# Moving eviction, combinations and snapshots between the slots of a convolution pipeline

## The chip, the cores and the metric

The kernel runs on one core of a Trainium2 chip. A core has TensorE (PE, matmuls, with PEld for its weight loads), VectorE (DVE), ScalarE (ACT), GpSimd (POOL) and SyncE (SP), each with a queue of its own that it works through in order; semaphores hold one engine until another has come far enough. In the main loop POOL and SP only issue transfers. The metric is the time of one execution on the device in microseconds, lower is better.

## The reference

x has the shape (16, 128, 112, 112), the weight (128, 128, 3, 3), all in float32. Each image is normalized over groups of four channels, sparsified so that of every four neighbouring channels the two largest by magnitude stay, convolved with a 3x3 kernel that is sparsified in the same way, and added to x with a bias:

```python
BLOCK, KEEP = 4, 2
def nm_sparsify_last(t):            # of each 4 neighbours, the 2 largest by magnitude stay
    b = t.reshape(-1, BLOCK)
    a = jnp.abs(b)
    topv, _ = jax.lax.top_k(a, KEEP)
    keep = (a >= topv[:, KEEP - 1:KEEP]) & (a != 0.0)
    return jnp.where(keep, b, 0.0).reshape(t.shape)
...
    xs = sparsify_input(x)          # along the channels of NCHW
    ws = sparsify_weight(weight)    # along the input channels of OIHW
    out = jax.lax.conv_general_dilated(xs, ws, window_strides=(1, 1), padding=((1, 1), (1, 1)), ...)
    return out + bias_p[None, :, None, None]
...
def _gn(v, G=32, eps=1e-5):         # normalizes by mean and variance of each image's group of 4 channels
...
    x = x + _L0_conv_ref(_gn(x), L0_conv_weight, L0_conv_bias_p)
```

## The kernel before

The 128 channels are the 128 partitions. An image is cut into seven chunks of 16 rows; the 112 chunks t = 0 to 111 are worked on one per **slot**, s = t mod 7 being the chunk's place in its image b. A chunk has two **quads** of eight rows; a quad's output is made as an even and an odd half (every second row each), which share part of their products. Four bank sets of PSUM are used in turn, one per quad; each has an even bank (index 0) and an odd bank (index 1).

**Preparing a chunk (several slots ahead).** SP loads the chunk in a block layout into one of two buffers `xb` (L277, four transfers). ScalarE takes `Abs` of it with the negated group mean as bias (`absolute`, L380). VectorE finds the second largest of four: `compare` is two instructions on pairs (L647, L648) and two on halves (L653, L655), `threshold` a maximum (L666) and the mask (L668). SP moves the mask into channel layout (L283, four transfers). `sparse` (L674) makes z, ScalarE's `high` (L388) its rounded half, VectorE's `low` (L680) the rest. `combine` forms four sums and differences of rows in v16, a ring of two chunks (L689 to L692).

**Computing a chunk.** TensorE's `product` is L928. For each quad it runs `first_step` (15 matmuls), `second_step` (12) and `last_step` (15, then the **injection** L985, which adds the crossed part to the odd bank and ends the quad). In a slot they come in this order, q being the quad: second(t, 0), first(t, 1), last(t, 0), second(t, 1), first(t+1, 0), last(t, 1). Behind `first_step` ScalarE copies the even bank (`keep_m1`, L397), behind `second_step` again (`keep_both`, L405): these are the snapshots. `last_step` waits for `keep_both`, the injection for VectorE's `cross` (L710), the difference of the two snapshots.

**Finishing a chunk.** ScalarE evicts each odd bank into xs (`evacuate_odd`, L417), then fills it with the residual and the bias for the chunk two ahead (`seed`, L432); `add_bias` (L423) adds the bias to the even rows. VectorE evicts both even banks in one instruction (`residual`, L721). POOL stores the chunk (L354) once `residual` and both `evacuate_odd` are done, waits for the store, and loads the chunk 14 ahead into its place (L358).

**Statistics.** ScalarE sums chunk t+12 and its squares (`add_up`, L443). In the slot s = 1 VectorE makes the channel statistics of the next image (`finish_tuples` L597 on, `channel_stats` L606, `keep_shift` L563); in s = 2 TensorE averages the means over the group behind last(t, 0) (L914), VectorE keeps them (`keep_means`, L611 to L616), TensorE averages the variance at the slot's end (L919), and VectorE keeps it (`keep_var`, L621). In s = 3 comes the root (`keep_scale`). For the first image this is one slot later, in a slot of its own (`late`). `absolute` of an image's first chunk also waits for that image's negated mean, which `keep_means` writes (L612).

What sets the order is the program text: each engine's slot is written out, the first two chunks (`HEAD` = 2) instruction by instruction. SP's slot ties the loads to the masks, in this order: the four moves of chunk t's mask, then the four loads of chunk t+2.

```python
                sp.wait_ge(mask_done, c + 1)
...
                ahead_by = 3 if t < 2 else 2
                if t != 2 and exists(t + ahead_by):
                    fi, fp, fk = ahead(i, p, s, ahead_by)
                    buf = xb_use(fi, fp, fk)[0]
                    load_block(2 * fi + fp, fk, xb[:, buf, :, :], xb_loaded[buf])
```

## Time and profile before

| what | value |
|---|---|
| median of 3 runs | 1907.03 us (1906.21 to 1907.13) |
| the profiled execution | 1906.77 us |
| its span in the trace | 1905.0 us |
| busy, share of the span: TensorE | 97% |
| VectorE | 94% |
| ScalarE | 73% |
| mean granted clock of TensorE | 0.996 |
| moved by the transfers | 336.4 MB, mean 177 GB/s |

The span is what the trace covers, from the first to the last instruction; 1.8 us lie around it. A timeline row gives start, duration, engine and line, and in brackets the engine's idle time before it with what ended it. Neighbours on VectorE and ScalarE start 0.08 to 0.1 us closer than their durations say, since the end of one overlaps the start of the next.

### The profile page before, as it was taken

The numbers are of one execution on the slowest core, as the hardware profiler recorded it, in microseconds if no ns is written. First come the engines' busy times: TensorE is split into PE (matmuls) and PEld (weight loads), VectorE is DVE, ScalarE is ACT, GpSimd is POOL, SyncE is SP. The second block draws the span as 40 slices with busy tenths as digits, with TensorE's granted clock in tenths as the row PEclk, the third lists the DMA queues.
The fourth block names the chain that finished last, engine by engine and source line by source line (L and its number), as shares of the span: only waits on it lengthen the run. The fifth ranks groups of instructions, "written<-read, shape, count | busy, mean of one in ns | idle before, by whom it ended". The sixth has DMA issues, their size and how long they took to land.

```text
span 1905.0 us, 25503 instructions
## 1 busy us (share of the span) xinstructions
PE 1842.2 (97%) x9727; PEld 952.7 (50%) x9727; DVE 1791.7 (94%) x1993; ACT 1393.7 (73%) x1689; POOL 123.0 (6%) x242
## 2 busy tenths in 40 slices
PE   1979999999999999999999999999999999999999
PEld 0435455555555555555555555555555555555554
DVE  8999999999999999999999999999999999999982
ACT  6877777777778777777777778777777777775542
POOL 1000000000000000000000000000000000000000
PEclk9989999999999999999999999999999999999999
DMA  7545555555555545555555555555555555553311
GB/s 274 189 151 200 173 190 188 169 189 179 189 179 186 190 170 190 183 187 187 174 189 173 191 184 182 191 172 190 178 187 186 181 189 169 189 170 125 131 74 78
DMA packets 162202, 336.40 MB, mean 177 GB/s; under 512 B 75744, under 2 KB 133216, under 8 KB 162080
## 3 DMA queue, kind: packets, MB, share of 16 engines
q0 software_dynamic: 32192, 205.08, 29.2%
q1 hardware_dynamic: 129888, 129.69, 22.6%
q8 instruction: 77, 1.26, 0.3%
q14 instruction: 45, 0.37, 0.1%
HBM read 206.24 MB, written 102.76 MB: 162 GB/s over the span
## 4 chain that ended last, share of the span: by engine, by line
PE 94%; DVE 2%; ACT 1%; issue 1%; DMA 1%; SPq 0%; POOL 0%; ACTq 0%; DVEq 0%; POOLq 0%
PE banks L928 91%; PE banks L985 2%; DMA xs<-x 1%; ACT junk L443 0%; DVE x L680 0%; ACT x L388 0%; DMA xb<-x 0%; SPq L277 0%; ACT xb L380 0%; DVE v L703 0%; DVE v L704 0%; DVE tmp L647 0%; DVE tmp L648 0%; DVE v L705 0%; POOL xs L322 0%
## 5 line engine op out<-in xcount | busy, mean ns | idle before, releaser
L928 PE MATMUL banks<-x,w_hi 128*128 128x444 f16 (+3 forms) x4032 | 834.5, 352 | 0.0
L928 PE MATMUL banks<-v,w_sum 128*128 128x444 f16 (+1 forms) x2688 | 585.0, 354 | 12.9 <-issue 10.2
L928 PEld LDWEIGHTS banks<-x,w_hi 128*128 128x128 f16 x4032 | 395.4, 98 | 367.7 <-issue 2.7
L443 ACT ACTIVATE junk<-xs,shift 128x1792 f16<-128x1792 f32 x216 | 384.2, 1779 | 43.5 <-DVE shift L565 35.6
L928 PEld LDWEIGHTS banks<-v,w_sum 128*128 128x128 f16 x2688 | 263.7, 99 | 256.2 <-issue 14.3
L417 ACT ACTIVATE xs<-banks,w_pow 128x448 f32<-128x448 f32 x224 | 139.9, 625 | 269.9 <-PE banks L985 269.8
L928 PE MATMUL banks<-v,w_lo 128*128 128x444 f16 (+1 forms) x1344 | 328.3, 353 | 2.8 <-ACT m L405 2.8
L928 PE MATMUL banks<-v,w_hi 128*128 128x444 f16 (+1 forms) x1344 | 328.6, 354 | 0.0
L680 DVE SCALAR_TENSOR_TENSOR x<-z,params,x 128x1792 f16<-128x1792 f32 x112 | 233.2, 2082 | 19.7 <-ACT x L388 19.5
L674 DVE SCALAR_TENSOR_TENSOR z<-xs,params,mask_c 128x1792 f32<-128x1792 f32 x112 | 232.8, 2078 | 0.0
L668 DVE TENSOR_TENSOR mask_b<-xb,tmp 128x1792 uint8<-128x1792 f32 x111 | 224.8, 2025 | 3.8
L397 ACT ACTIVATE m<-banks 128x448 f16<-128x448 f32 x224 | 121.4, 542 | 144.5 <-PE banks L928 144.5
L388 ACT ACTIVATE x<-z,params 128x1792 f16<-128x1792 f32 x112 | 199.8, 1784 | 32.2 <-DVE z L674 32.0
L380 ACT ACTIVATE xb<-xb,params 128x1792 f32<-128x1792 f32 x111 | 197.1, 1776 | 3.9 <-DVE params L612 3.3
L928 PEld LDWEIGHTS banks<-v,w_lo 128*128 128x128 f16 x1344 | 131.6, 98 | 126.2 <-ACT m L405 3.7
L928 PEld LDWEIGHTS banks<-v,w_hi 128*128 128x128 f16 x1344 | 131.8, 98 | 123.4 <-issue 0.7
L432 ACT ACTIVATE banks<-xs,seed_bias,w_pow 128x448 f32<-128x448 f32 x224 | 163.0, 728 | 7.3
L354 POOL DMA_DIRECT2D out<-xs x111 | 59.6, 537 | 1327.7 <-DVE xs L721 1317.0
L689 DVE TENSOR_TENSOR v<-x 128x1792 f16<-128x1792 f16 x108 | 118.0, 1092 | 25.5 <-PE banks L985 20.3
L721 DVE SCALAR_TENSOR_TENSOR xs<-banks,w_pow,xs 128x896 f32<-128x896 f32 x111 | 127.1, 1145 | 6.0 <-PE banks L985 6.0
L647 DVE TENSOR_TENSOR tmp<-xb 128x896 f32<-128x896 f32 x111 | 120.4, 1085 | 0.1
L648 DVE TENSOR_TENSOR tmp<-xb 128x896 f32<-128x896 f32 x111 | 120.4, 1085 | 0.0
(90 smaller groups left out, 1224.8 us busy)
## 6 DMA issues: line engine op xcount, KB each, us to landing
xs<-x POOLq DMA_DIRECT2D x112, 896.0 KB, 4.8
xb<-x SPq DMA_DIRECT2D x444, 224.0 KB, 3.3
out<-xs POOLq DMA_DIRECT2D x111, 896.0 KB, 3.8
mask_c<-mask_b SPq DMA_DIRECT2D x448, 56.0 KB, 1.9
xs<-x SPq DMA_DIRECT2D x4, 224.0 KB, 4.0
v<-weight SPq DMA_DIRECT2D x1, 576.0 KB, 3.6
out<-xs POOLq DMA_DIRECT2D x1, 448.0 KB, 2.8
out<-xs SPq DMA_DIRECT2D x1, 448.0 KB, 2.5
```

Of the source, the lines that this page charges most:

```text
L380: nc.scalar.activation(blk, blk, ACT.Abs, bias=params[:, p, 1:2], scale=1.0).then_inc(abs_done, 1)
L388: nc.scalar.activation(rows(0, k), z[:, :], ACT.Copy, scale=params[:, p, 2:3]).then_inc(hi_done, 1)
L397: nc.scalar.activation(m16[:, q, :], banks[:, bank_set(p, s, q), 0, 0:TPIX], ACT.Copy, scale=2 * MSCALE).then_inc(m1_kept, 1)
L417: nc.scalar.activation(rows_of(p, s, 1)[:, q * QP:(q + 1) * QP, :], odd_bank(p, s, q), ACT.Copy, scale=w_pow[:, 3:4]).then_inc(odd_done, 1)
L432: nc.scalar.activation(odd_bank(p, s, q), rows_of(p, s, 1)[:, q * QP:(q + 1) * QP, :], ACT.Identity, bias=seed_bias[:, 0:1], scale=w_pow[: ...
L443: nc.scalar.activation(junk[:, :], xs[:, p, pix(k)], ACT.Square if square else ACT.Identity, bias=shift[:, 0:1], scale=1.0, accum_out=sums ...
L647: V.tensor_tensor(tmp[:, 0:2, :], blk[:, 0:2, :], blk[:, 2:4, :], ALU.min).then_inc(pair_min, 1)
L668: V.tensor_tensor(mask_b[:, :, :], blk, tmp[:, 1:2, :].to_broadcast([P, BLOCK, QPIX]), ALU.is_ge).then_inc(mask_done, 1)
L674: V.scalar_tensor_tensor(out=z[:, :], in0=xs[:, p, pix(k)], scalar=params[:, p, 0:1], in1=mask_c[:, :], op0=ALU.subtract, op1=ALU.mult).th ...
L680: V.scalar_tensor_tensor(out=rows(1, k), in0=z[:, :], scalar=params[:, p, 2:3], in1=rows(0, k), op0=ALU.mult, op1=ALU.subtract).then_inc(l ...
L721: V.scalar_tensor_tensor(out=rows_e, in0=e_banks, scalar=w_pow[:, 3:4], in1=rows_e, op0=ALU.mult, op1=ALU.add).then_inc(even_done, 1)
L928: return nc.tensor.matmul(dst[:, :, u:v], w, src[:, :, u + dx:v + dx], start=start, stop=stop, skip_group_check=True)
```

## The change

VectorE's slot now begins with the eviction of the chunk before (`residual(t - 1)`). `combine` is split in two: `combine_inner` and `combine_outer` make chunk t+1's v16 around `cross(t, 0)`, in slot t; before, all four instructions stood at the end of slot t-1, ahead of the eviction. `cross(t, 1)` moves ahead of `threshold`, `keep_var` ahead of `low`; the statistics end the slot. ScalarE takes the eviction and the seed of the second odd bank in the next slot, behind that slot's first snapshot; `add_bias` and `absolute` move ahead of the eviction of the first bank, `high` ahead of `keep_m1(t+1, 0)`. TensorE's variance product goes ahead of last(t, 1). The code of slots 0 and 1, and SP's and POOL's, is unchanged.

```diff
+        def before(p, s):
+
+            m = CHUNKS * p + s - 1
+            return m // CHUNKS % 2, m % CHUNKS
...
                 sums_now = [(c // 2 // CHUNKS, c // CHUNKS % 2, c % CHUNKS, sums_before(c // CHUNKS, c % CHUNKS))
                             for c in summed_now]
                 keep_both(t, p, s, 0)
+                if t > HEAD:
+                    evacuate_odd(t - 1, *before(p, s), 1)
+                    if exists(t + 1):
+                        ni, nq, nk = ahead(i, p, s, 1)
+                        seed(t + 1, nq, nk, 1)
                 if t == HEAD:
                     second_sum(4, True)
                 keep_m1(t, p, s, 1)
@@ -522,34 +532,35 @@
                     second_sum(5, True)
                 if s == use_at(b) and exists(t + CHUNKS):
                     square_root(b + 1)
-                for fi, fp, fk, before in sums_now[0:1]:
-                    add_up(fi, fp, fk, False, before)
+                for fi, fp, fk, before_sum in sums_now[0:1]:
+                    add_up(fi, fp, fk, False, before_sum)
+                if exists(t + 2):
+                    add_bias(t + 2, *ahead(i, p, s, 2))
+                late = b == 0 and s == 3
+                if exists(t + 5) and t != 2 and not late:
+                    absolute(t + 5, *ahead(i, p, s, 5))
                 evacuate_odd(t, p, s, 0)
                 if exists(t + 2):
                     ni, nq, nk = ahead(i, p, s, 2)
                     seed(t + 2, nq, nk, 0)
-                    add_bias(t + 2, ni, nq, nk)
-                late = b == 0 and s == 3
                 if late:
                     high(t + 3, *ahead(i, p, s, 3))
                     absolute(t + 4, *ahead(i, p, s, 4))
                 keep_both(t, p, s, 1)
+                if exists(t + 3) and not late:
+                    high(t + 3, *ahead(i, p, s, 3))
                 if exists(t + 1):
                     ni, nq, nk = ahead(i, p, s, 1)
                     keep_m1(t + 1, nq, nk, 0)
-                if exists(t + 3) and not late:
-                    high(t + 3, *ahead(i, p, s, 3))
-                if exists(t + 5) and t != 2:
+                if late:
                     absolute(t + 5, *ahead(i, p, s, 5))
-                for fi, fp, fk, before in sums_now[0:1]:
-                    add_up(fi, fp, fk, True, before + 1)
-                for fi, fp, fk, before in sums_now[1:]:
-                    add_up(fi, fp, fk, False, before)
-                    add_up(fi, fp, fk, True, before + 1)
-                evacuate_odd(t, p, s, 1)
-                if exists(t + 2):
-                    ni, nq, nk = ahead(i, p, s, 2)
-                    seed(t + 2, nq, nk, 1)
+                for fi, fp, fk, before_sum in sums_now[0:1]:
+                    add_up(fi, fp, fk, True, before_sum + 1)
+                for fi, fp, fk, before_sum in sums_now[1:]:
+                    add_up(fi, fp, fk, False, before_sum)
+                    add_up(fi, fp, fk, True, before_sum + 1)
+                if t == LAST:
+                    evacuate_odd(t, p, s, 1)
 
             slots(slot, HEAD)
 
...
                 V.scalar_tensor_tensor(out=rows(1, k), in0=z[:, :], scalar=params[:, p, 2:3], in1=rows(0, k),
                                        op0=ALU.mult, op1=ALU.subtract).then_inc(lo_done, 1)
 
-            def combine(c, i, p, k, lows):
-
+            def transform(c, p, k):
+
+                ring = (p * CHUNKS + k) % 2
+                d = [x16[:, :, k * CROWS + n:k * CROWS + n + CROWS - 1:2, :] for n in range(4)]
+                return v16[:, ring], d
+
+            def combine_inner(c, i, p, k, lows):
 
                 dve.wait_ge(lo_done, lows)
-                ring = (p * CHUNKS + k) % 2
-                d0, d1, d2, d3 = (x16[:, :, k * CROWS + n:k * CROWS + n + CROWS - 1:2, :] for n in range(4))
-                V.tensor_tensor(v16[:, ring, 0], d0, d2, ALU.subtract)
-                V.tensor_tensor(v16[:, ring, 1], d1, d2, ALU.add)
-                V.tensor_tensor(v16[:, ring, 2], d2, d1, ALU.subtract)
-                V.tensor_tensor(v16[:, ring, 3], d3, d1, ALU.subtract).then_inc(v_done, QUADS)
+                dve.wait_ge(quad_done, QUADS * (c - 1))
+                v, (d0, d1, d2, d3) = transform(c, p, k)
+                V.tensor_tensor(v[:, 1], d1, d2, ALU.add)
+                V.tensor_tensor(v[:, 2], d2, d1, ALU.subtract)
+
+            def combine_outer(c, i, p, k):
+
+                v, (d0, d1, d2, d3) = transform(c, p, k)
+                V.tensor_tensor(v[:, 0], d0, d2, ALU.subtract)
+                V.tensor_tensor(v[:, 3], d3, d1, ALU.subtract).then_inc(v_done, QUADS)
 
             def combine_half(c, q):
 
...
             middles(4)
             threshold(4, 0, 0, 4)
             combine_half(3, 0)
-            residual(1, 1, 0)
+            residual(1, 0, 1)
             compare(5, 0, 0, 5)
             sparse(4, 0, 0, 4)
             threshold(5, 0, 0, 5)
             low(4, 0, 0, 4)
             combine_half(3, 1)
 
-            def late_slot(i, b, p, s, t):
+            def slot(i, b, p, s, t):
+                more = exists(t + CHUNKS)
+                late = b == 0 and s == means_at(b)
+                if t > HEAD:
+                    residual(t - 1, *before(p, s))
+                if t > HEAD and exists(t + 1):
+                    combine_inner(t + 1, *ahead(i, p, s, 1), t + 3 if exists(t + 2) else t + 2)
                 cross(t, 0)
-                sparse(t + 3, *ahead(i, p, s, 3))
-                keep_means(b + 1, 1 - p, bank_set(p, s, -1))
-                low(t + 3, *ahead(i, p, s, 3))
-                compare(t + 4, *ahead(i, p, s, 4))
-                cross(t, 1)
-                threshold(t + 4, *ahead(i, p, s, 4))
-                keep_var(b + 1, bank_set(p, s, -1))
-                dve.wait_ge(quad_done, QUADS * (t + 1))
-                combine(t + 2, *ahead(i, p, s, 2), t + 4)
-                residual(t, s, p)
-
-            def slot(i, b, p, s, t):
-                if b == 0 and s == means_at(b):
-                    late_slot(i, b, p, s, t)
-                    return
-                more = exists(t + CHUNKS)
-                cross(t, 0)
+                if t > HEAD and exists(t + 1):
+                    combine_outer(t + 1, *ahead(i, p, s, 1))
+                if late:
+                    sparse(t + 3, *ahead(i, p, s, 3))
+                    keep_means(b + 1, 1 - p, bank_set(p, s, -1))
+                    low(t + 3, *ahead(i, p, s, 3))
                 if exists(t + 4):
                     compare(t + 4, *ahead(i, p, s, 4))
-                if s == means_at(b) and more:
+                if s == means_at(b) and more and not late:
                     keep_means(b + 1, 1 - p, bank_set(p, s, -1))
                 if s == use_at(b) and more:
                     keep_scale(b + 1, 1 - p)
-                if exists(t + 3):
+                if exists(t + 3) and not late:
                     sparse(t + 3, *ahead(i, p, s, 3))
-                if exists(t + 4):
-                    threshold(t + 4, *ahead(i, p, s, 4))
                 if t == LAST:
                     last_residual(s, p, 0)
                 cross(t, 1)
-                if exists(t + 3):
+                if exists(t + 4):
+                    threshold(t + 4, *ahead(i, p, s, 4))
+                if s == means_at(b) and more:
+                    keep_var(b + 1, bank_set(p, s, -1))
+                if exists(t + 3) and not late:
                     low(t + 3, *ahead(i, p, s, 3))
                 if s == means_at(b) - 1 and more:
 
                     finish_tuples(b + 1, sums_before(b + 2, 0))
-                if s == means_at(b) and more:
-                    keep_var(b + 1, bank_set(p, s, -1))
-                if exists(t + 2):
-
-                    dve.wait_ge(quad_done, QUADS * (t + 1))
-                    combine(t + 2, *ahead(i, p, s, 2), t + 4 if exists(t + 3) else t + 3)
-                if s == means_at(b) - 1 and more:
                     channel_stats()
                 if s == means_at(b) - 1 and exists(t + 2 * CHUNKS):
                     keep_shift(i + 1, p)
                 if t == LAST:
                     last_residual(s, p, 1)
-                else:
-                    residual(t, s, p)
 
             slots(slot, HEAD)
 
@@ -1021,10 +1029,10 @@
                 if exists(t + 1):
                     ni, nq, nk = ahead(i, p, s, 1)
                     first_step(t + 1, nq, nk, 0)
+                if s == means_at(b) and more:
+
+                    var_product(b + 1, bank_set(p, s, -1))
                 last_step(t, p, s, 1)
-                if s == means_at(b) and more:
-
-                    var_product(b + 1, bank_set(p, s, -1))
 
             slots(slot)
 
```

On ScalarE, a usual slot in the middle of the program; before:

```order
L443 ACTIVATE junk,sums<-xs,shift 128x1792
L417 ACTIVATE xs<-banks,w_pow 128x4x112
L432 ACTIVATE banks<-xs,seed_bias,w_pow 128x448
L423 ACTIVATE xs<-xs,bias_s 128x8x112
L405 ACTIVATE m<-banks 128x448
L397 ACTIVATE m<-banks 128x448
L388 ACTIVATE x<-z,params 128x1792
L380 ACTIVATE xb<-xb,params 128x1792
L443 ACTIVATE junk,sums<-xs,shift 128x1792
L417 ACTIVATE xs<-banks,w_pow 128x4x112
```

After the change, from the seed at the slot's start on:

```order
L437 ACTIVATE banks<-xs,seed_bias,w_pow 128x448
L402 ACTIVATE m<-banks 128x448
L448 ACTIVATE junk,sums<-xs,shift 128x1792
L428 ACTIVATE xs<-xs,bias_s 128x8x112
L385 ACTIVATE xb<-xb,params 128x1792
L422 ACTIVATE xs<-banks,w_pow 128x4x112
L437 ACTIVATE banks<-xs,seed_bias,w_pow 128x448
L410 ACTIVATE m<-banks 128x448
L393 ACTIVATE x<-z,params 128x1792
L402 ACTIVATE m<-banks 128x448
L448 ACTIVATE junk,sums<-xs,shift 128x1792
```

Ahead of the slot's second `keep_both` (L405, now L410) there stood sum, eviction, seed and bias; now it is sum, bias, `Abs` (L380, now L385), eviction and seed. The eviction and seed of the second bank have left the slot's end.

On VectorE, from `sparse` in one slot to the first `cross` of the next and beyond; before:

```order
L674 SCALAR_TENSOR_TENSOR z<-xs,params,mask_c 128x1792
L666 TENSOR_TENSOR tmp<-tmp 128x448
L668 TENSOR_TENSOR mask_b<-xb,tmp 128x1792
L710 TENSOR_TENSOR m<-m 128x448
L680 SCALAR_TENSOR_TENSOR x<-z,params,x 128x1792
L689 TENSOR_TENSOR v<-x 128x1792
L690 TENSOR_TENSOR v<-x 128x1792
L691 TENSOR_TENSOR v<-x 128x1792
L692 TENSOR_TENSOR v<-x 128x1792
L721 SCALAR_TENSOR_TENSOR xs<-banks,w_pow,xs 128x8x112
L710 TENSOR_TENSOR m<-m 128x448
```

After the change:

```order
L685 SCALAR_TENSOR_TENSOR z<-xs,params,mask_c 128x1792
L730 TENSOR_TENSOR m<-m 128x448
L677 TENSOR_TENSOR tmp<-tmp 128x448
L679 TENSOR_TENSOR mask_b<-xb,tmp 128x1792
L691 SCALAR_TENSOR_TENSOR x<-z,params,x 128x1792
L741 SCALAR_TENSOR_TENSOR xs<-banks,w_pow,xs 128x8x112
L705 TENSOR_TENSOR v<-x 128x1792
L706 TENSOR_TENSOR v<-x 128x1792
L730 TENSOR_TENSOR m<-m 128x448
L711 TENSOR_TENSOR v<-x 128x1792
L712 TENSOR_TENSOR v<-x 128x1792
```

The mask (L668, now L679) stood ahead of the slot's second `cross` (L710, now L730) and is behind it; between `low` (L680, now L691) and the eviction (L721, now L741) stood four combinations, and now nothing.

On TensorE, the end of a slot s = 2; before:

```order
L928 MATMUL banks<-v,w_lo 128x448
L928 MATMUL banks<-v,w_lo 128x4x111 x2
L928 MATMUL banks<-v,w_hi 128x4x111 x2
L928 MATMUL banks<-v,w_hi 128x448
L928 MATMUL banks<-x,w_hi 128x448
L928 MATMUL banks<-x,w_hi 128x4x111 x6
L928 MATMUL banks<-x,w_hi 128x448 x2
L985 MATMUL banks<-m,inject_s 128x448
L919 MATMUL banks<-small,avg_c 128x1
L928 MATMUL banks<-v,w_sum 128x448
```

After the change:

```order
L927 MATMUL banks<-small,avg_c 128x1
L936 MATMUL banks<-v,w_lo 128x448
L936 MATMUL banks<-v,w_lo 128x4x111 x2
L936 MATMUL banks<-v,w_hi 128x4x111 x2
L936 MATMUL banks<-v,w_hi 128x448
L936 MATMUL banks<-x,w_hi 128x448
L936 MATMUL banks<-x,w_hi 128x4x111 x6
L936 MATMUL banks<-x,w_hi 128x448 x2
L993 MATMUL banks<-m,inject_s 128x448
L936 MATMUL banks<-v,w_sum 128x448
```

The variance's product (L919, now L927) stood behind the injection (L985, now L993) and is now ahead of the last step.

## Rows read from the trace of the kernel before

**Rows 1.** The page (part 1); the windows, with their columns; the waits of TensorE's loads.
```profile
PE 1842.2 (97%) x9727; PEld 952.7 (50%) x9727; DVE 1791.7 (94%) x1993; ACT 1393.7 (73%) x1689; POOL 123.0 (6%) x242
...
core 0: us, PE busy (x) PEld busy (x) DVE busy (x) ACT busy (x) POOL busy (x), PEclk, DMA share, GB/s
400.00:600.00 200.00, 199.89 (x1062) 103.50 (x1060) 192.28 (x215) 152.59 (x187) 12.78 (x24) 1.00 0.54 181
...
PEld banks L985 <- DVE m L710: 23.4, 30, 9.6
```

**Rows 2.** Timeline, injections of TensorE and VectorE's statistics; start, duration; page part 5.
```profile
118.70 0.16 DVE L597 TENSOR_SCALAR tuple_tmp<-sums 128x7 f32<-128x7 f32 x1
...
124.17 1.15 DVE L721 SCALAR_TENSOR_TENSOR xs<-banks,w_pow,xs 128x896 f32<-128x896 f32 x1
...
153.63 0.36 PE L985 MATMUL banks<-m,inject_s 128*128 128x448 f16 x1
...
161.79 0.35 PE L985 MATMUL banks<-m,inject_s 128*128 128x448 f16 x1
...
1822.42 0.35 PE L985 MATMUL banks<-m,inject_s 128*128 128x448 f16 x1
...
L689 DVE TENSOR_TENSOR v<-x 128x1792 f16<-128x1792 f16 x108 | 118.0, 1092 | 25.5 <-PE banks L985 20.3
```

**Rows 3.** Timeline of a slot s = 2 (799 to 818); last, landing of loads.
```profile
799.58 1.15 DVE L721 SCALAR_TENSOR_TENSOR xs<-banks,w_pow,xs 128x896 f32<-128x896 f32 x1
...
801.09 0.36 PE L985 MATMUL banks<-m,inject_s 128*128 128x448 f16 x1
...
804.02 0.15 DVE L611 COPY params<-banks 128x1 f32<-128x1 f32 x1
...
806.54 0.73 PE L928 MATMUL banks<-v,w_lo 128*128 128x448 f16 x3
...
807.18 2.02 DVE L668 TENSOR_TENSOR mask_b<-xb,tmp 128x1792 uint8<-128x1792 f32 x1
...
809.57 0.36 PE L985 MATMUL banks<-m,inject_s 128*128 128x448 f16 x1
...
811.79 2.54 SPq L277 DMA_DIRECT2D xb<-x  x4
...
817.46 0.54 POOL L354 DMA_DIRECT2D out<-xs  x1 [11.29 <-DVE xs L721]
...
DMA to landing us min/median/max: 2.9/3.2/3.8
```

**Rows 4.** Timeline around the longest stall behind the head (191 to 194).
```profile
191.51 0.61 ACT L417 ACTIVATE xs<-banks,w_pow 128x448 f32<-128x448 f32 x1
...
192.83 0.52 ACT L405 ACTIVATE m<-banks 128x448 f16<-128x448 f32 x1
...
193.38 0.39 DVE L710 TENSOR_TENSOR m<-m 128x448 f16<-128x448 f16 x1 [1.49 <-ACT m L405]
...
193.41 0.74 PE L928 MATMUL banks<-v,w_lo 128*128 128x448 f16 x3 [1.85 <-ACT m L405]
```

**Rows 5.** Timeline, ScalarE's `Abs` and the snapshot behind it.
```profile
131.27 1.77 ACT L380 ACTIVATE xb<-xb,params 128x1792 f32<-128x1792 f32 x1
...
132.95 0.52 ACT L405 ACTIVATE m<-banks 128x448 f16<-128x448 f32 x1
```

**Rows 6.** Timeline, 90 to 97; landing of these loads; page part 6, the store.
```profile
90.36 2.03 DVE L668 TENSOR_TENSOR mask_b<-xb,tmp 128x1792 uint8<-128x1792 f32 x1
...
94.45 1.14 DVE L721 SCALAR_TENSOR_TENSOR xs<-banks,w_pow,xs 128x896 f32<-128x896 f32 x1
...
94.97 2.54 SPq L277 DMA_DIRECT2D xb<-x  x4
...
96.28 0.54 POOL L354 DMA_DIRECT2D out<-xs  x1 [11.13 <-DVE xs L721]
...
DMA to landing us min/median/max: 2.9/4.4/5.7
...
out<-xs POOLq DMA_DIRECT2D x111, 896.0 KB, 3.8
```

More of the change, by code:

```diff
@@ L710, in cross, with residual @@
                 V.tensor_tensor(m16[:, q, :], m16[:, q, :], m16[:, 2, :], ALU.subtract).then_inc(crossed, 1)
-            def residual(t, k, p):
+            def residual(t, p, k):
                 dve.wait_ge(quad_done, QUADS * (t + 1))
@@ L1023, in slot @@
                     first_step(t + 1, nq, nk, 0)
-                last_step(t, p, s, 1)
                 if s == means_at(b) and more:
                     var_product(b + 1, bank_set(p, s, -1))
+                last_step(t, p, s, 1)
             slots(slot)
```

## The prediction

> **What bounds the kernel now.** I read the page first, then the windows, then the timelines of all engines side by side. TensorE is busy for 97% of the span, VectorE for 94%, ScalarE for 73% [rows 1]. In a stretch of 200 us in the middle TensorE has 199.9 busy us and VectorE 192.3, at a granted clock of 1.00 [rows 1]. So TensorE is the bound, and VectorE stands close behind it. One quad takes TensorE 8.16 us (161.79 less 153.63 [rows 2]), 16.3 a slot; its matmuls stand 0.19 apart. What can be won is small. The list of waits has 30 late loads of the injection's weights behind VectorE's `cross` [rows 1]; in the steady part it is two injections per image that start 0.19 us late (15 matmuls from 806.54 end their turn at 809.38, the injection starts at 809.57 [rows 3]), and 2 us are lost once, at 193.41, where ScalarE's three sums stand ahead of a snapshot [rows 4].
>
> Names: K is the start of ScalarE's snapshot `keep_both(t, 1)` (L405). TensorE goes on with the last step 0.58 behind K (192.83 to 193.41), VectorE with `cross(t, 1)` 0.55 behind it (193.38) [rows 4]. From an injection, the last step of the next quad starts 5.45 later (801.09 to 806.54), 0.15 of it the mean's product [rows 3], so 5.30 else. Measured from the injection that ends the slot before, the last step of a slot's second quad is due at 8.14 + 5.30 = 13.44, and K costs TensorE nothing up to 12.86.
>
> **What the edits do by themselves.** No instruction is added or taken away. (1) VectorE: `cross(t, 1)` goes ahead of the threshold and the mask, `cross(t, 0)` stands behind an eviction and two combinations (3.1 us) rather than behind four and an eviction (5.1). Both late injections per image should be met: 14 x 0.38 = 5.3 us, all on the path. (2) ScalarE: the eviction and seed of the second bank go behind the next slot's first snapshot; that takes 1.3 us from ahead of it (191.51 to 192.83 [rows 4]), and the `Abs` is moved forward too. The 2.0 us at 193.41 should go. (3) The variance's product costs the same 0.15 in either place; its input is ready some 4 us ahead, so it is costed at nothing. That is 7.3 us to win, if nothing new ends last.
>
> **What is late next.** The `Abs` of block t+5 (`absolute`) stood behind K and `high`; now it is ahead of K, before `evacuate_odd(t, 0)`. Every instruction behind it waits with it: eviction, seed, snapshot, and through the snapshot TensorE's last step and VectorE's `cross(t, 1)`. It waits for two things that didn't matter before.
>
> First, the block's load. SP issues the load of chunk c+2 behind the mask of chunk c. With the new order this closes a loop through one slot: `Abs`, eviction, seed, K, cross, threshold, mask, load, next `Abs`. Its terms by distance of starts: Abs 1.68 (131.27 to 132.95 [rows 5]), eviction and seed 1.32, K to cross 0.55 [rows 4], cross 0.30, threshold 0.65, mask 2.03 to its end [rows 3]: 6.55 us. Then L, from the mask's end to the landing of the last of the four loads. Where nothing else moves: the mask ends at 809.2, the first load is issued at 811.79, the fourth 1.94 behind it, and it lands 3.8 later at most: 817.5, L = 8.3 [rows 3]. That loop of 14.9 us fits in 16.3.
>
> But L doesn't stay alone. In the kernel before, the store `out<-xs` leaves behind the four combinations and the eviction, at 817.46 [rows 3], just when the loads have landed. The eviction now follows `low` at once: mask's end, low 2.0 (less 0.1 of overlap), eviction 1.14, 0.69 until POOL issues (95.59 to 96.28 [rows 6]), so the store is issued 3.75 us behind the mask's end. The trace has this pattern once, in the hand-written head: the mask ends at 92.39, the store goes out at 96.28, 3.9 behind it, and the loads issued from 94.97 take up to 5.7 us to land: 94.97 + 1.94 + 5.7 = 102.6, so L = 10.2 [rows 6]. Bounds for L: 8.3 (no contention) and 8.3 + 3.8, the store's whole time to landing [rows 6], 12.1. I take 10.2, since it has the same distance, the same sizes and the same queues. The loop is then 6.55 + 0.02 + 10.2 = 16.77 us, 0.5 longer than TensorE's slot. It breaks even at L = 9.7.
>
> The Trainium skill (DMA: Bandwidth & Descriptors, "Issuing engines are not separate DMA queues") says that transfers of all issuing engines end up on the same 16 DMA engines and interleave. The trace agrees: loads issued by SP take 5.7 us instead of 3.8 beside a store of POOL's [rows 6, 3]. By separate queues the loop would be 14.9 us and cost nothing; by the shared ones it is 16.8.
>
> Second, the negated mean. In the slot s = 2 of every image the chunk t+5 is an image's first, and its `Abs` also waits for `keep_means`, which stands in VectorE's row behind eviction, combinations, `cross(t, 0)` and `compare`. From an unhurried slot start this gives: VectorE 0.9 late (the statistics of the slot before, 1.45 us: 124.17 less 118.70 less four combinations of 1.0, their 1.09 less an overlap of 0.09 [rows 2]), then eviction, `cross` and `compare` as from 799.58 to 804.02 [rows 3], 4.44, and the four combinations, 4.0, together 8.43, so the mean at 9.3, the Abs at 9.65, K at 12.65; due is 13.16 there (a mean's and a variance's product later, 2 x 0.15). It just fits, with 0.5 to spare. In the same slot the kernel pays nothing yet, but K has moved to 12.65 from 9.95 (where it would be undisturbed: the first bank's injection at 8.14, 0.5 until its eviction starts, then 1.3), and the store of the next slot meets the loads at 3.8. So each image is pushed into the contended state; with L over 9.7 it doesn't come back.
>
> **The sum in that state.** From K to K a usual slot takes 16.77. At s = 2 it is 0.55 + 0.30 + 0.65 + 1.95 + 2.0 (low) + 1.45 (statistics) + 8.43 + 0.07 + 0.25 (mean to Abs) + 3.0 = 18.66. Slots 5 to 106 hold 14 slots s = 2 and 88 others: 88 x 16.77 + 14 x 18.66 = 1737. The kernel before takes 1822.42 - 153.63 = 1668.8 us for the same slots, its late injections and the 2 us among them [rows 2]. That is +68. Slots 3 and 4 I put at +1 (an estimate: some 1 us won by the earlier snapshot, then the first contended load; -1 to +2.5). Slots 107 to 111 have no Abs and go at TensorE's pace. Span 1905.0 + 69 = 1974; the profiled execution stands at 1906.77, 1.8 above its span, and 0.3 below the median. So **1975 us**.
>
> **Rivals.**
> *A, the contended loop,* as above. For it: the one place of the trace with this distance. Against: it is one place, and 0.5 us is little. Each 0.1 us of L is 8.8 us. L from 9.9 to 10.6 gives 1949 to 2010; this is its own range. TensorE's idle stands ahead of the last step of second quads.
> *B, the loads land in time* (L under 9.7 at a distance of 3.8, for instance because the store yields). Then K falls back slot by slot after s = 2, the store moves away from the loads, and what is left is the 7.3 us: 1899.5. It decides at L = 9.7. For it: a store issued late into the loads may cost less than one whole transfer; against it: 1.9 us of contention were measured, 1.4 are needed.
> *C, the half-way case*: L about 9.6; K comes back by 0.1 or 0.2 a slot, and s = 2 still costs some 0.5 an image. 14 x 0.5 = 7 eats the 7.3: 1907.
> *D, a mild loop*, L from 9.7 to 9.9 or mixed: 1912 to 1945.
> That the change doesn't reach its aim (late crosses stay) I hold for unlikely: `cross(t, 1)` needs only K + 0.55, and is due 2.5 us behind that.
>
> **How the numbers follow.** A 0.62, D 0.10, C 0.08, B 0.20. So slower by over 0.2% 0.72, within 0.2% 0.08, faster 0.20 (0.2%, 3.8 us, is about what a measurement of this kernel can tell from no change). The likeliest is A at 1975, alone 1949 to 2010. To leave out no more than two in ten the range has to reach to B: 1899 to 2005, losing the upper end of A and a few of B.
>
> **What would show it.** A right: ScalarE idle ahead of `Abs`, released by DMA xb<-x, 1 to 3 us a slot; VectorE idle ahead of `cross` behind the snapshot L410; TensorE idle some 0.5 us ahead of most last steps of second quads and 2 at s = 2, with busy share down to 94%; median time to landing of `xb<-x` over 4 instead of 3.3 us; the store issued under 4 us behind the mask's end. B right: no such waits, TensorE at 199.9 of 200, injections never late. The step on the mean is wrong if ScalarE isn't released by L623 once per image. The prediction fails if the loads beside a store land under 9.7 us behind the mask, or if DVE reaches the mask by another way than behind K.

## The result and the profile after the change

The changed kernel takes 2000.0 us (median of 5 runs, 1997.6 to 2005.1), the kernel before 1907.03 in the same comparison (1906.21 to 1907.21): the ratio is 1.049 [1.048, 1.051], so it is slower. The profiled execution took 2000.0 us with a span of 1998.2, 93 more than before. The forecast was 1975 us, between 1899 and 2005.

The page of the changed kernel, parts 1, 4 and 6:

```profile
PE 1860.6 (93%) x9727; PEld 951.8 (48%) x9727; DVE 1787.2 (89%) x1993; ACT 1387.6 (69%) x1689; POOL 123.0 (6%) x242
...
DMA 25%; DVE 24%; SPq 20%; ACT 16%; issue 9%; PE 6%; ACTq 0%; DVEq 0%
...
xb<-x SPq DMA_DIRECT2D x444, 224.0 KB, 4.9
out<-xs POOLq DMA_DIRECT2D x111, 896.0 KB, 5.9
```

Its windows, and its list of waits (us in total, times, longest):

```profile
400.00:600.00 200.00, 191.25 (x1008) 97.99 (x1006) 182.26 (x202) 141.70 (x172) 12.80 (x24) 1.00 0.53 176
```

```profile
ACT xb L385 <- DMA xb<-x: 311.1, 89, 7.3
...
DVE m L730 <- ACT m L410: 165.0, 110, 4.6
...
ACT xb L385 <- DVE params L623: 78.1, 15, 6.2
PE banks L936 <- ACT m L410: 77.2, 88, 4.4
```

The instructions are the same in number and busy time; idle time has come in on all engines. TensorE had 199.89 busy us of 200 in the middle [rows 1] and has 191.25, at the same granted clock of 1.00. The chain that ended last shows the new bound: no engine leads it. It goes round through transfers, VectorE, SP's queue and ScalarE. One turn of it, from the chain of the changed kernel (start, duration, what):

```profile
1000.04 2.04 DVE mask_b L679
...
1002.09 0.57 SPq L288
...
1004.00 0.60 SPq L288
...
1004.65 0.60 SPq L282
...
1005.94 0.60 SPq L282
...
1006.59 6.46 DMA xb<-x
...
1013.07 1.79 ACT xb L385
1014.86 0.53 ACT xs L422
...
1016.08 0.53 ACT m L410
...
1016.64 0.04 DVE m L730
...
1016.95 0.63 DVE tmp L677
...
1017.60 2.04 DVE mask_b L679
```

From mask to mask it is 17.56 us; TensorE needs 16.3 [rows 2]. K is, as in the prediction, the start of the slot's second snapshot (now L410), and L the time from the mask's end to the landing of the last load. In this turn L is 11.0 us (1002.08 to 1013.05), which is at the long end: 4.5 us pass until SP issues the last of the eight transfers, and 6.5 more until it has landed. The timeline of the same turn has the store that meets the loads, issued 3.76 us behind the mask's end at 1002.06, and TensorE and VectorE waiting for K (1016.08):

```profile
1004.65 2.54 SPq L282 DMA_DIRECT2D xb<-x  x4
...
1005.82 0.55 POOL L359 DMA_DIRECT2D out<-xs  x1 [10.26 <-DVE xs L741]
...
1013.07 1.79 ACT L385 ACTIVATE xb<-xb,params 128x1792 f32<-128x1792 f32 x1 [4.08 <-DMA xb<-x]
...
1016.08 0.52 ACT L410 ACTIVATE m<-banks 128x448 f16<-128x448 f32 x1
...
1016.64 0.39 DVE L730 TENSOR_TENSOR m<-m 128x448 f16<-128x448 f16 x1 [2.14 <-ACT m L410]
...
1016.66 0.74 PE L936 MATMUL banks<-v,w_lo 128*128 128x448 f16 x3 [1.09 <-ACT m L410]
```

Worked out from the starts of L410 in every slot: from K to K it takes 17.02 us in the 88 usual slots from 5 to 106, and 18.63 in the 14 slots s = 2, together 1758.6. The first and last K of that stretch bear it out, 153.63 and 1912.21. L is 10.45 on average over the 87 turns of that stretch in which the `Abs` waited for its load.

The timeline around an s = 2 slot (t = 44; injections L993, K L410):

```profile
824.72 0.52 ACT L410 ACTIVATE m<-banks 128x448 f16<-128x448 f32 x1
...
828.15 0.35 PE L993 MATMUL banks<-m,inject_s 128*128 128x448 f16 x1
...
840.39 1.79 ACT L385 ACTIVATE xb<-xb,params 128x1792 f32<-128x1792 f32 x1 [5.20 <-DVE params L623]
...
843.40 0.52 ACT L410 ACTIVATE m<-banks 128x448 f16<-128x448 f32 x1
...
843.98 1.30 PE L936 MATMUL banks<-v,w_lo 128*128 128x448 f16 x3 [1.97 <-ACT m L410]
...
848.49 0.35 PE L993 MATMUL banks<-m,inject_s 128*128 128x448 f16 x1
...
860.60 0.52 ACT L410 ACTIVATE m<-banks 128x448 f16<-128x448 f32 x1
```

Here the `Abs` waits 5.2 us, not for its load but for the negated mean, and the step from K to K is 18.68.

### The profile page after: what moved, and what is told of

The parts are those of the page before. It is cut to its first block, busy times and chain, and to the rows that moved or that the text cites. A ratio compares the mean times of both kernels' runs of the same rounds, so it can differ in the third digit from the quotient of the medians.

```text
span 1998.2 us, 25503 instructions
## 1 busy us (share of the span) xinstructions
PE 1860.6 (93%) x9727; PEld 951.8 (48%) x9727; DVE 1787.2 (89%) x1993; ACT 1387.6 (69%) x1689; POOL 123.0 (6%) x242
## 4 chain that ended last, share of the span: by engine, by line
DMA 25%; DVE 24%; SPq 20%; ACT 16%; issue 9%; PE 6%; ACTq 0%; DVEq 0%
DMA xb<-x 25%; SPq L288 11%; DVE mask_b L679 10%; ACT xb L385 9%; SPq L282 9%; PE banks L936 6%; DVE tmp L677 3%; ACT m L410 3%; ACT xs L422 3%; DVE x L691 2%; DVE tmp L658 1%; DVE tmp L659 1%; DVE v L705 1%; DVE v L706 1%; DVE v L711 1%
## 5 line engine op out<-in xcount | busy, mean ns | idle before, releaser
L385 ACT ACTIVATE xb<-xb,params 128x1792 f32<-128x1792 f32 x111 | 198.4, 1789 | 389.2 <-DMA xb<-x 311.1
L936 PE MATMUL banks<-v,w_lo 128*128 128x444 f16 (+1 forms) x1344 | 330.3, 355 | 77.6 <-ACT m L410 77.2
L691 DVE SCALAR_TENSOR_TENSOR x<-z,params,x 128x1792 f16<-128x1792 f32 x112 | 232.7, 2077 | 4.0 <-ACT x L393 4.0
L730 DVE TENSOR_TENSOR m<-m 128x448 f16<-128x448 f16 x224 | 86.7, 387 | 165.0 <-ACT m L410 165.0
L936 PEld LDWEIGHTS banks<-v,w_lo 128*128 128x128 f16 x1344 | 123.9, 98 | 219.4 <-ACT m L410 114.1
L679 DVE TENSOR_TENSOR mask_b<-xb,tmp 128x1792 uint8<-128x1792 f32 x111 | 224.7, 2025 | 3.8
L410 ACT ACTIVATE m<-banks 128x448 f16<-128x448 f32 x224 | 119.4, 533 | 110.6 <-PE banks L936 110.6
L402 ACT ACTIVATE m<-banks 128x448 f16<-128x448 f32 x224 | 120.0, 536 | 54.3 <-PE banks L936 54.3
L741 DVE SCALAR_TENSOR_TENSOR xs<-banks,w_pow,xs 128x896 f32<-128x896 f32 x111 | 127.0, 1144 | 14.4 <-PE banks L993 14.4
L658 DVE TENSOR_TENSOR tmp<-xb 128x896 f32<-128x896 f32 x111 | 120.1, 1082 | 0.1
```

Of the source, the lines that this page charges most:

```text
L385: nc.scalar.activation(blk, blk, ACT.Abs, bias=params[:, p, 1:2], scale=1.0).then_inc(abs_done, 1)
L410: nc.scalar.activation(m16[:, 2, :], banks[:, bank_set(p, s, q), 0, 0:TPIX], ACT.Copy, scale=MSCALE).then_inc(both_kept, 1)
L679: V.tensor_tensor(mask_b[:, :, :], blk, tmp[:, 1:2, :].to_broadcast([P, BLOCK, QPIX]), ALU.is_ge).then_inc(mask_done, 1)
L691: V.scalar_tensor_tensor(out=rows(1, k), in0=z[:, :], scalar=params[:, p, 2:3], in1=rows(0, k), op0=ALU.mult, op1=ALU.subtract).then_inc(l ...
L936: return nc.tensor.matmul(dst[:, :, u:v], w, src[:, :, u + dx:v + dx], start=start, stop=stop, skip_group_check=True)
```

## The experiments

The theory: a closed loop through `Abs`, K, `cross`, mask and the load sets the pace, its load slowed by the store that now goes out beside it; the wait for the mean feeds it once per image. The rivals: a cost in the edits themselves; a mean that delays the slot whatever the loads do; a general slowing of the transfers. Each experiment is the changed kernel with one edit, if nothing else is said. The kernel before, run beside them, had medians between 1906.5 and 1907.0; ratios are to it.

**Taking K out of the loop.** The `Abs` goes back behind K and `high`.

```diff
-                if exists(t + 5) and t != 2 and not late:
-                    absolute(t + 5, *ahead(i, p, s, 5))
                 evacuate_odd(t, p, s, 0)
...
-                if late:
+                if exists(t + 5) and t != 2:
                     absolute(t + 5, *ahead(i, p, s, 5))
```

> The changed kernel, with one edit undone: Abs of block t+5 stands behind the slot's second snapshot, high and keep_m1 again; the rest of the change stays. Loop theory (Abs ahead of the snapshot closes a loop of snapshot, cross, mask, loads beside the store, Abs): the loop is cut, loads may take 10.4 us behind the mask and nobody on the path waits; TensorE near 199.9 of 200 us, no late injections: 1898 to 1903. Rival, the order on VectorE (eviction at the slot's start, mask behind the cross) is what loses: still 1970 to 2000. Rival, half of it is the wait for the mean: it goes too, so this run doesn't tell that apart from the loop.

Measured: 1898.98 us, ratio 0.996 [0.9945, 0.9975]. One line of ScalarE's order costs 101 us, and the rest of the change wins 8. The timeline of this kernel shows that the contention is still there and harmless. In the turn below the store is issued 4.2 us behind the mask's end, the loads take up to 5.7 us to land, and L is 10.2; but the `Abs` of this block starts only at 1047.28, 5.2 us after they have landed. Over slots 5 to 106 L is 9.9 on average here. TensorE's window is full:

```profile
1029.89 2.02 DVE L677 TENSOR_TENSOR mask_b<-xb,tmp 128x1792 uint8<-128x1792 f32 x1
...
1034.50 2.54 SPq L282 DMA_DIRECT2D xb<-x  x4
...
1036.08 0.54 POOL L359 DMA_DIRECT2D out<-xs  x1 [11.19 <-ACT xs L422]
...
1047.28 1.78 ACT L385 ACTIVATE xb<-xb,params 128x1792 f32<-128x1792 f32 x1
...
DMA to landing us min/median/max: 3.0/4.3/5.7
```

```profile
400.00:600.00 200.00, 200.00 (x1065) 104.28 (x1064) 193.31 (x217) 154.09 (x187) 13.38 (x25) 1.00 0.55 185
```

**Taking the store off the loads.** POOL's store also waits until the loads of chunk t+6 have landed.

```diff
                 pool.wait_ge(even_done, t + 3)
+                if t > 2 and exists(t + 6):
+                    fi, fp, fk = ahead(i, p, s, 6)
+                    buf, uses = xb_use(fi, fp, fk)
+                    pool.wait_ge(xb_loaded[buf], 64 * uses)
                 pool.dma_start(out_chan[b, :, pix(s)], xs[:, p, pix(s)]).then_inc(stored[p][s], 16)
```

> The changed kernel, POOL issues the store of a chunk only when the loads behind the last mask have landed; nothing else moves, Abs stays ahead of the snapshot. Loop theory with contention: loads land 8.4 us behind the mask's end, the loop is 15 us, shorter than TensorE's slot of 16.3; the mean's wait just fits: 1899 to 1905. Rival, the loads are slow without the store, or the chain through Abs is too long by itself: 1960 to 2000. Rival, contention is gone but the mean's wait stalls TensorE in every image (14 x 0.5 to 2 us): 1907 to 1930.

Measured: 1903.29 us, 0.998 [0.9971, 0.9989], with L at 8.7 on average. This is the contention's own test: the order of all instructions is that of the changed kernel, the loads land in time, and 97 us are gone. Six waits of TensorE for a snapshot are left, the longest 1.1 us, five of them at s = 2:

```profile
573.94 1.79 ACT L389 ACTIVATE xb<-xb,params 128x1792 f32<-128x1792 f32 x1 [4.35 <-DVE params L627]
...
577.52 0.74 PE L940 MATMUL banks<-v,w_lo 128*128 128x448 f16 x3 [1.11 <-ACT m L414]
```

**The loads ahead of the mask's moves.** SP issues chunk t+2's four loads first and the four moves behind them, from t = 3 on.

```diff
             def slot(i, b, p, s, t):
-                move_mask(t)
+                sp.wait_ge(mask_done, t + 1)
+                if t < 3:
+                    move_mask(t)
...
+                if t >= 3:
+                    move_mask(t)
```

> The changed kernel, SP issues the four loads of the next block ahead of the four moves of the mask, from chunk 3 on; both still wait for the mask. The four moves take SP 2.6 us to issue, and the loads come forward by that, ahead of the store's data. Loop theory: the last load lands some 6 us behind the mask's end instead of 10.4, the loop is under 13 us and cut off from TensorE; what is left is the mean's wait as with the late store: 1899 to 1904. Rival, the loads are slow whenever a store is near and SP's order is no matter: 1960 or more. Rival, the masks now come too late for sparse: over 1910, with VectorE idle ahead of sparse, released by DMA mask_c<-mask_b.

Measured: 1900.7 us, 0.9967 [0.9955, 0.998]. L falls from 10.45 to 6.0. That is more than the 2.6 us that the moves take to issue. The remaining 1.8 us is what the late store took off L (10.45 to 8.7), and the loads now leave well ahead of the store:

```profile
999.75 2.53 SPq L282 DMA_DIRECT2D xb<-x  x4
1002.32 2.54 SPq L287 DMA_DIRECT2D mask_c<-mask_b  x4
...
1005.06 0.54 POOL L362 DMA_DIRECT2D out<-xs  x1 [11.38 <-ACT xs L425]
```

**The mask ahead of `cross(t, 1)`,** where it stood before; K no longer leads to the mask.

```diff
-                cross(t, 1)
                 if exists(t + 4):
                     threshold(t + 4, *ahead(i, p, s, 4))
+                cross(t, 1)
```

> The changed kernel with one edit undone: VectorE's threshold and mask stand ahead of the slot's second cross again. Abs stays ahead of the snapshot and the store stays early (4 us behind the mask, loads landing over 10 us behind it). Loop theory: the mask no longer waits for the snapshot, the loop is open, Abs waits for its load now and then by under 1 us: 1899 to 1906. Rival, an early store and slow loads are enough to lose: 1960 or more.

Measured: 1902.27 us, 0.9979 [0.997, 0.9989]; TensorE has 200.00 of 200 us, though the `Abs` still waits 50.8 us in total for its loads. The mask now ends earlier, so the store is issued 5.0 to 5.9 us behind it in nearly all slots, and not the 4 us expected; L is 9.3 on average. This run alone therefore doesn't separate an open loop from faster loads; the kernel with VectorE's part alone, below, does. So four cuts at four places of the ring, in ScalarE's, VectorE's, POOL's and SP's order, each bring the time to 1899 to 1903.

**Changing the loop's length.** First only the maximum of `threshold` (L677 of the changed kernel, 0.65 us of the loop) goes ahead of `cross(t, 1)`. Then, the other way, `add_bias` goes between eviction and seed, which lengthens the way to K.

```diff
+                if exists(t + 4):
+                    largest(t + 4)
                 cross(t, 1)
```

> The changed kernel, of the threshold only the maximum (0.65 us) stands ahead of the slot's second cross, the mask stays behind it: the loop from snapshot to snapshot is shorter by 0.65 us, at s = 2 too. Loop theory, linear: 102 slots x 0.65 = 66 us less, about 1934; somewhat less than that where the slot reaches TensorE's own 16.3: 1910 to 1940. Rival, the loop isn't what sets the slot: within 5 us of 2000.

```diff
-                if exists(t + 2):
-                    add_bias(t + 2, *ahead(i, p, s, 2))
...
                 evacuate_odd(t, p, s, 0)
                 if exists(t + 2):
+                    add_bias(t + 2, *ahead(i, p, s, 2))
```

> The changed kernel, add_bias (0.93 us) stands between the eviction of the first bank and the seed, so between Abs and the snapshot, and no longer ahead of Abs, where ScalarE waits for the loads anyway. Loop theory, linear: 102 slots x 0.93 = 95 us more, 2093, 2085 to 2105. Rival, the loop isn't what sets the slot, ScalarE has 30% of idle time and hides 0.9 us: within 10 us of 2000.

Measured: 1932.92 us (1.0145 [1.0128, 1.0162]) and 2078.48 us (1.0898 [1.0882, 1.0914]). The first took 0.65 x 102 = 66 us off, and 67 were measured. The second fell 15 short of its expectation, and the timeline says why (ScalarE of that kernel):

```profile
1015.41 0.62 ACT L422 ACTIVATE xs<-banks,w_pow 128x448 f32<-128x448 f32 x1
1015.93 1.03 ACT L428 ACTIVATE xs<-xs,bias_s 128x896 f32<-128x896 f32 x1
1016.86 0.71 ACT L437 ACTIVATE banks<-xs,seed_bias,w_pow 128x448 f32<-128x448 f32 x1
1017.51 0.53 ACT L410 ACTIVATE m<-banks 128x448 f16<-128x448 f32 x1
```

From eviction to K it is 2.10 us instead of 1.31 in the changed kernel: the bias starts 0.52 behind the eviction, where the seed started 0.65 behind it. So 0.79 went in, and 102 x 0.79 = 81 stands beside 78.5 measured. The time therefore follows the length of the loop in both directions, though neither edit adds or takes away any work.

**The mean.** Only at s = 2 the `Abs` goes behind the snapshot; and then the same with the late store.

```diff
-                if exists(t + 5) and t != 2 and not late:
+                if exists(t + 5) and t != 2 and not late and s != 2:
                     absolute(t + 5, *ahead(i, p, s, 5))
...
-                if late:
+                if late or (exists(t + 5) and t != 2 and s == 2):
```

> The changed kernel, in the slots s = 2 alone Abs stands behind the second snapshot, so no snapshot waits for the mean; all other slots as changed. Loop theory: the loop is closed in six of seven slots, each image still 1.4 us shorter than in the changed kernel (the 18.7 us slot goes, VectorE's own lateness stays): about 1980, 1965 to 1985. Rival, the mean's wait is what pushes each image into the slow state and it would recover without it: 1899 to 1925.

> The changed kernel with the store behind the loads and Abs behind the snapshot in the slots s = 2. With the store late alone the trace has five stalls of TensorE of 0.4 to 1.2 us in slots s = 2, 4.1 us in all, and 1903.3. If these are the mean's wait, they go: 1899 to 1900. Rival, they come from VectorE's late slots whatever Abs waits for: 1903.

Measured: 1982.36 us (1.0396 [1.038, 1.0411]) and 1898.64 (0.996 [0.9945, 0.9975]). The wait for the mean is worth 17.6 us, 1.3 an image, and the loop keeps the rest without it: from K to K it takes 13.3 us at s = 2, where K no longer waits for the `Abs`, 21.1 at s = 3, where it does again, and 17.0 in the others. The first two together are 34.4, two turns of 17.2.

**The change's parts alone.** First the kernel before with VectorE's and TensorE's new order, that is the hunks of the change from `transform` on; ScalarE stays as it was. Of it:

```diff
+                if t > HEAD:
+                    residual(t - 1, *before(p, s))
...
                 cross(t, 1)
-                if exists(t + 3):
+                if exists(t + 4):
+                    threshold(t + 4, *ahead(i, p, s, 4))
```

> The kernel before, with VectorE's and TensorE's part of the change alone; ScalarE's order is that of before. Loop theory: Abs is behind the snapshot, so no loop, though the store is early: the late injections are met, 1899 to 1905; loads beside the store over 10 us behind the mask. Rival, VectorE's order costs by itself: 1930 or more.

Then the kernel before with the hunks ahead of `transform`, ScalarE's order alone. Of it:

```diff
+                if exists(t + 5) and t != 2 and not late:
+                    absolute(t + 5, *ahead(i, p, s, 5))
                 evacuate_odd(t, p, s, 0)
```

> The kernel before, with ScalarE's part of the change alone. VectorE's mask stands ahead of the second cross, so the loop isn't closed through the snapshot, and the store leaves 8.3 us behind the mask, behind the loads. Loop theory: no stall per slot. Left is the mean's wait: keep_means ends some 11.2 us behind the slot's first injection, Abs 11.4, snapshot 14.4, due at 13.0: 1.4 us a slot s = 2, 14 times, 20 us, less the 2 us of the longest stall: 1920 to 1930. Rival, Abs ahead of the snapshot loses by itself, whatever VectorE does: 1960 or more. Rival, the mean's wait is hidden: 1903 to 1908.

Measured: 1900.89 us (0.997 [0.9958, 0.9982]) and 1900.01 (0.9965 [0.9951, 0.9979]). Either part wins 6 to 7 us; only together do they close the loop. In the first, loads and store meet as in the changed kernel: L is 10.15 on average in slots 5 to 106, which would make a closed loop of 16.7 us, and yet no `Abs` waits for its load. For the second 1920 to 1930 were expected, which missed by 20 to 30 us; its rival (1903 to 1908, the mean's wait is hidden) was nearer, and also too slow. At s = 2 (timeline) the mean comes in time:

```profile
789.68 0.35 PE L996 MATMUL banks<-m,inject_s 128*128 128x448 f16 x1
...
799.73 1.79 ACT L385 ACTIVATE xb<-xb,params 128x1792 f32<-128x1792 f32 x1 [1.78 <-DVE params L623]
...
802.74 0.52 ACT L410 ACTIVATE m<-banks 128x448 f16<-128x448 f32 x1
803.32 0.74 PE L939 MATMUL banks<-v,w_lo 128*128 128x448 f16 x3
```

K stands 13.06 behind the injection, just when it is due. I had put the mean's end at 11.2 behind the injection, with VectorE's wait for ScalarE's sums (1.4 us an image) carried over from the kernel before. With ScalarE's new order that wait is gone, and the negated mean was ready 10.0 behind the injection.

**The variance's product** back behind the injection, on top of the first experiment's edit.

```diff
+                last_step(t, p, s, 1)
                 if s == means_at(b) and more:
...
-                last_step(t, p, s, 1)
```

> The run with Abs behind the snapshot (1899.0), and the variance's product behind the injection again. The prediction costed its place at nothing: 1899, within 1. Rival: keep_var now stands ahead of low in VectorE's row and waits for a product that comes only at the slot's end, some 1 to 3 us later: VectorE falls behind at each s = 2, and TensorE with it, 1905 to 1930.

Measured: 1898.21 us, 0.9959 [0.9944, 0.9974], against 1898.98: no difference beyond 0.2%.

**A better head.** On top of that one, the crosses and snapshots of chunk 2 stand earlier in the hand-written order, where TensorE still waits.

```diff
                     second_sum(5, False)
+                    evacuate_odd(t, p, s, 0)
+                    seed(t + 2, 0, 4, 0)
+                    keep_both(t, p, s, 1)
                     high(4, 0, 0, 4)
+                    keep_m1(t + 1, 0, 3, 0)
                     absolute(6, 0, 0, 6)
...
             residual(1, 0, 1)
+            cross(2, 0)
             compare(5, 0, 0, 5)
...
             threshold(5, 0, 0, 5)
+            cross(2, 1)
```

> The run with Abs behind the snapshot and the variance's product behind the injection (1898.2), and the longest stall of the kernel attacked: 9.2 us ahead of the injection of chunk 2's first quad, in the head. VectorE's cross(2, 0) stands behind residual(1) instead of 12 us later, cross(2, 1) behind threshold(5), and ScalarE evicts and takes the snapshots of chunk 2 ahead of high(4) and Abs of chunk 6. If TensorE's wait is for this order alone, 9 us of it and the slow clock behind it (2.6 us) go: 1887. VectorE is busy without a break there, so I expect part of it to come back as a wait for the combinations of chunk 4, which are ready only at 122: 1891 to 1895. Rival: all of it comes back: 1898.

Measured: 1897.68 us, 0.9951 [0.9936, 0.9966]; the rival held. The wait of 9.2 us is gone, but TensorE waits anew, 5.13 us at 117.96, 0.99 at 123.36 and 2.31 at 131.29, together 8.4. It is the lowest median of all, but no more than 0.5 us below the one before it.

## Why the prediction was right or wrong

*TensorE is the bound, 7.3 us to win:* right. With the loop open, the changed order gives 1898.2 to 1899.0, some 8 us less than before, and TensorE is busy 200.00 of 200 us.

*The new wait of the `Abs` closes a loop:* right, and shown by four cuts and by two changes of its length. ScalarE had over a quarter of its time free and set the pace nonetheless.

*The store meets the loads:* right; issued 3.75 us behind the mask's end by the working, 3.76 in the turn shown. The median time to landing of `xb<-x` is 4.9 us on the page; in a quiet slot it was 2.9 to 3.8 [rows 3]. The late store shows that the meeting is the cause. The Trainium skill (DMA: Bandwidth & Descriptors, "Issuing engines are not separate DMA queues") has transfers of all issuers share the 16 DMA engines, and this agrees: the same loads land at L = 8.7 without POOL's store and at 10.45 with it. The section also calls the issuing time usually small relative to the transfer. For one load this agrees, 0.60 us against a median of 4.9 to landing; but eight issues in a row, usually 4.5 us, are over 40% of L.

*L = 10.2:* this is the term that was mis-sized. It was taken from the one place in the head; the mean is 10.45. In 62 of the 87 turns the eight issues took the 4.5 us of the working, and L was 10.36; in the other 25 they took longer, up to 6.9 us, and L was 10.67. So one part of the 0.25 us lies in the landing, and the other in SP's own issuing, which the prediction took as constant; why SP is sometimes slower stays open. The loop is then 6.55 + 0.02 + 10.45 = 17.02, as measured, and not 16.77. 88 x 0.25 = 22; from injection to injection slots 5 to 106 took 1757 us instead of 1737, which is 20 of the 24 us by which the span exceeds its forecast of 1974. The prediction said that 0.1 us of L is worth 8.8, and that held. Three slips of addition in the prediction are small beside it: its terms of 6.55 give 6.53 (6.55 is what the turn shown measures), those of 18.66 give 18.65, and 1974 + 1.8 + 0.3 is 1976, not 1975.

*Slots 3 and 4 at +1:* wrong; it was +5.1, the other 4 us. The changed kernel's timeline:

```profile
140.31 0.54 POOL L359 DMA_DIRECT2D out<-xs  x1 [12.73 <-DVE xs L741]
141.08 3.68 SPq L282 DMA_DIRECT2D xb<-x  x4
...
145.02 0.54 POOL L363 DMA_DIRECT2D xs<-x  x1 [4.17 <-DMA out<-xs]
...
150.62 1.79 ACT L385 ACTIVATE xb<-xb,params 128x1792 f32<-128x1792 f32 x1 [7.29 <-DMA xb<-x]
...
154.21 1.08 PE L936 MATMUL banks<-v,w_lo 128*128 128x448 f16 x3 [4.39 <-ACT m L410]
```

In this first turn the store goes out ahead of the loads, 1.8 us behind the mask's end, and the reload of xs joins them too: L is 12.1. SP's issuing is slow as well here (3.68 us for the four loads instead of 2.54). I had counted one contended load of the usual size. After the 4.39 us gap TensorE's granted clock falls as well (0.86 from 148 to 160), so that the three matmuls take 1.08.

*s = 2 at 18.66:* right, 18.63. What I took from it, that the mean is what pushes each image back into the contended state, was too strong: without that wait the loop goes on by itself, as L is well over the break-even of 9.7. With L under it (the late store) the mean costs some 5 us, 1903.3 against 1898.6, where I had 0.5 to spare.

*The variance's product at nothing:* right. *The signs to look for:* ScalarE's idle ahead of the `Abs` is 3.5 us a wait (311.1 over 89), over the 1 to 3 forecast; TensorE waits 0.9 (77.2 over 88), at s = 2 2.0; its share is 93%, not 94; L623 is the releaser 15 times. Rivals B, C and D were out: in the 87 turns in which the `Abs` waited for its load L was never under 9.9.

## What to carry to other kernels

Before a wait is moved ahead of something, follow it all the way round: engine, queue, transfer, and back to itself. Sum the circle, including each transfer's time to issue, and hold it against the slot; a circle that is 0.7 us too long costs that in every slot, whatever share of time its engines have free. Cutting or shortening it at one link is enough, as four different links showed here. And when work moves, see where the transfers behind it land: here an earlier eviction, good by itself, put an 896 KB store on top of the loads that the new order had just begun to wait for.

## What the runs showed of the hardware

- What the store costs the loads depends on when it is issued. Over slots 5 to 106 of the kernel before, the changed one and all others but the one with the loads first, by the distance from the mask's end to the store's issue:

| store issued behind the mask's end | turns | L on average |
|---|---|---|
| 3.7 to 5.0 us | 574 | 10.45 us |
| 5.0 to 5.5 us | 209 | 10.0 us |
| 5.5 to 6.0 us | 74 | 9.0 us |
| 6.1 to 7.3 us | 57 | 8.4 us |
| 8 us or more | 412 | 8.6 us |

  Up to 5.0 us the price is flat, and from about 6 us on it is nothing. The loop's break-even of 9.7 lies in between, near 5.5 us; the changed kernel stands at 3.75. The store pays as well: its median time to landing rose from 3.8 us to 5.9 [rows 6].
- After TensorE's gap at s = 2 (2.0 us in 13 of 14 slots) its granted clock fell in 4 of the 14. In the one shown, the window from 843 to 848 is at 0.66, which is part of the time at 1.2 and part at 2.4 GHz:

```profile
843.00:848.00 5.00, 4.02 (x13) 1.74 (x14) 4.01 (x5) 4.80 (x6) 0.00 (x0) 0.66 0.07 29
```

  The slot's closing injection came 20.34 us behind the one before it (828.15 to 848.49), against 18.68 from K to K, and yet the next K came 17.20 later (843.40 to 860.60), about as usual. Over the four such slots the next K came 17.06 later on average, over the other ten as well. Where a loop beside TensorE sets the pace, TensorE's reserve takes up a slower clock.
- An instruction put between two others of ScalarE cost less than its duration: the bias of 1.03 us lengthened the way by 0.79.
